# Token pairs 2 to 7 of the middle stage placed between the first chunk of shared-expert products

## The chip, the core and the metric

The kernel runs on one core of a Trainium2 chip. The core has five engines, each with its own queue of instructions that it works through in order: TensorE (PE, matrix products; PEld is its loading of the stationary operand), VectorE (DVE), ScalarE (ACT), GpSimd (POOL) and SyncE (SP, which here only issues transfers). They meet by semaphores. The metric is the device time of one execution in microseconds.

## What is computed

One transformer block on 2048 tokens (2 sequences of 1024) of width 512, in float32:

```
mod = (silu(c) @ wmod)                       # sa, ca, ga, sb, cb, gb: rows of 512 per sequence
x1  = x + ga * (attention(norm(x)*(1+ca)+sa) @ Wproj.T + bproj)
h2  = norm(x1) * (1 + cb) + sb
p   = softmax(h2 @ Wr);  topw, topi = top_k(p, 4);  topw = topw / sum(topw)
shared = (silu(h2 @ Wsg) * (h2 @ Wsu)) @ Wsd * sigmoid(h2 @ Wse)      # 1408 hidden columns
expert e of 32: y = (silu(xe @ Wg[e]) * (xe @ Wu[e])) @ Wd[e]         # 352 hidden columns, at most 64 tokens
out = x1 + gb * (shared + sum over the 4 chosen experts of topw * y)
```

A token's place among the 64 of an expert is its running count over all earlier tokens, so the router has to see the tokens in order, and no expert's tokens are complete before the last token is routed.

## The kernel before, in words

Three parts follow one another. **Prologue and attention** (up to 671 us of the span) leave the attention's context, transposed, in HBM (`ctx_t`). They are the same in both kernels but for a small detail: before, the second norm's table `1 + cb` is made on POOL in the middle stage, and the gate row `gb` is stored twice.

**The middle stage** (`middle`) goes over 8 pairs of token tiles (a pair is 2 x 128 tokens; r is 0 or 1 within it). For pair i: SP loads the context (`load_ct`) and x (`load_xt`); ACT and DVE split the context into a high and a low part (`split`, `low_ct`: `ct_h`, `ct_l`); PE multiplies it by the split Wproj into `ps_y` (`project`, 12 products of 128x512 and the bias); DVE gates it, adds x, stores `x1` and takes the norm's statistics (`residual`); POOL raises the variance to the power -1/2 (`rsqrt`, L1107); DVE makes `h2` (`modulate`); PE transposes it (`transposes`) and ACT copies it out twice (`copies`); PE multiplies by the router's weights (`logits`); DVE takes the maximum (`router_max`), ACT the exponentials (`exps`), DVE the top four, their weights and the places in the experts (`route`, with a small product on PE in its middle, `positions`); POOL sends each token's row to its four experts in HBM by 8 indirect transfers a pair (`send_rows`, L911: 4 choices x 2 tiles). All are in a loop of three unrolled ends and a hardware loop; on POOL the power for pair i+1 stands ahead of the sends of tile (i,0), and the sends of tile (i,1) behind it in the next turn.

**The feed-forward** (`ffn`) starts after a barrier of all engines. The 2048 tokens are 4 chunks of 512. A chunk takes 11 steps (j), one for each 128 hidden columns of the shared expert: 12 products for the gate, 12 for the up part, 12 for the down part of the step before, each of 128x512 (`gate_up`, `down`). DVE and ACT split the weights of the step (`split`: `ws_h`, `ws_l`) and the hidden values (`gu`, `gu_h`, `gu_l`). The routed experts run two at a time (16 pairs e) in four stages at "points", two to a step: transpose the tokens, gate and up (32 products), transpose the hidden values, down (12 products in the profile's 128x512 form and the rest). Tables at the top of `ffn` set the points: 6 expert pairs in chunk 0, 5 in chunk 1, 5 in chunk 2, none in the last. There is one buffer for an expert pair's gate and up weights (`e_gu`, 2816 KB), one for its down weights. In the last chunk POOL fetches the experts' results by 64 indirect transfers (L1617: 16 tiles x 4), and ACT and DVE weigh and add them (`first_row`, `combine`); at each chunk's end DVE gates the four accumulated tiles and adds them (L1841, L1844).

SP works through the feed-forward's transfers in the order written. It first waits until the last of the sends has landed, then issues the first expert pair's tokens and weights.

Of the kernel before, what the change touches and what calls it, by code (L numbers as in the profile page):

```python
# [20 lines left out]
ALU = mybir.AluOpType  # L21
ACT = mybir.ActivationFunctionType
AX = mybir.AxisListType
# [38 lines left out]
def adaln_kernel(nc, x, wqk, wv, wproj, bproj, wr_se, c, wmod, wsh, wgu, wd_a, wd_b, out):  # L62

    mod_rows = nc.dram_tensor("mod_rows", (4, B, D), F32).ap()
    gb_rows = nc.dram_tensor("gb_rows", (CH, D), F32).ap()
# [8 lines left out]
    with ExitStack() as top:  # L74
        ident = top.enter_context(nc.sbuf_tensor("ident", [P, P], F32))


        part = top.enter_context(nc.sbuf_tensor("part", [P, 2, S], F32R))
        wp_raw = part[:].rearrange("p h s -> p (h s)").rearrange("p (k n) -> p k n", k=KT).bitcast(F32)
        prologue_and_attention(nc, x, wqk, wv, wproj, c, wmod, mod_rows, gb_rows, sum_d, inv_d, ctx_t, xe_d,  # L80
                               ident, part)
        slots = top.enter_context(nc.sbuf_tensor("slots", [P, TT, TOPK], U32))
        wtop = top.enter_context(nc.sbuf_tensor("wtop", [P, TT, TOPK], F32))
        gbt = top.enter_context(nc.sbuf_tensor("gbt", [P, B, D], F32))
        with ExitStack() as mid:
            wp_h = mid.enter_context(nc.sbuf_tensor("wp_h", [P, KT, D], F32R))
            wp_l = mid.enter_context(nc.sbuf_tensor("wp_l", [P, KT, D], F32R))
            sgate = mid.enter_context(nc.sbuf_tensor("sgate", [P, TT], F32))
            h2h = mid.enter_context(nc.sbuf_tensor("h2h", [P, KT, T], F32R))
            h2l = mid.enter_context(nc.sbuf_tensor("h2l", [P, KT, T], F32R))  # L90

            first = {
                "w_raw": mid.enter_context(nc.sbuf_tensor("ws_raw", [P, 3, 3 * D], F32)),

                "h2": mid.enter_context(nc.sbuf_tensor("h2", [P, 2, 2, D], F32)),
                "slot_i": mid.enter_context(nc.sbuf_tensor("slot_i", [P, 2, 2, TOPK], U32)),
                "s_sc": [[mid.enter_context(nc.semaphore(f"scattered{q}{r}")) for r in range(2)]
                         for q in range(2)],
                "s_wl": [mid.enter_context(nc.semaphore(f"ws_loaded{n}")) for n in range(3)],
            }  # L100
            middle(nc, x, wp_raw, wp_h, wp_l, bproj, wr_se, mod_rows, ctx_t, x1_d, xe_d,
                   ident, slots, wtop, gbt, sgate, h2h, h2l, wsh, first)
            ffn(nc, first, wp_raw, wp_h, wsh, wgu, wd_a, wd_b, x1_d, res_d, xe_d, ye_d, gb_rows, ident, sgate, h2h, h2l,
                slots, wtop, gbt, out)


def prologue_and_attention(nc, x, wqk, wv, wproj, c, wmod, mod_rows, gb_rows, sum_d, inv_d, ctx_t, xe_d,
                           ident, part):
    with ExitStack() as ctx:
# [8 lines left out]
        prologue(nc, x, wqk, wv, c, wmod, mod_rows, gb_rows, xe_d, ident, hth, htl, v_all, wqk_h, wqk_l)  # L118
# [3 lines left out]
def prologue(nc, x, wqk, wv, c, wmod, mod_rows, gb_rows, xe_d, ident, hth, htl, v_all, wqk_h, wqk_l):  # L122
# [3 lines left out]
    with ExitStack() as ctx:  # L126
# [67 lines left out]
        def _(eng):  # L194
# [23 lines left out]
            gb_v = gb_rows.rearrange("(b r) d -> r b d", b=B)  # L218
            for n in range(CH // B):
                eng.dma_start(gb_v[n], rows[96:96 + B, 1, :]).then_inc(s_rowst, 16)  # L220
            hold(eng, passed, s_rowst, 16 * (4 + CH // B))
# [114 lines left out]
        def _(eng):  # L336
# [26 lines left out]
            def rows_out():  # L363
                eng.wait_ge(s_modk, 2 * KT)
                for n in range(4):
                    cp = eng.tensor_copy(rows[32 * n:32 * n + B, 1, :], ps_rest[32 * n:32 * n + B, :])
                cp.then_inc(s_rows, 1)
# [539 lines left out]
def send_rows(eng, xe_d, first, q, r):  # L907

    for k in range(TOPK):
        index = bass.IndirectOffsetOnAxis(ap=first["slot_i"][:, q, r, k:k + 1], axis=0)  # L910
        eng.indirect_dma_start(out=xe_d, out_offset=index, in_=first["h2"][:, q, r], in_offset=None,  # L911
                               bounds_check=SLOTS - 1, oob_is_err=False).then_inc(first["s_sc"][q][r], 16)


def middle(nc, x, wp_raw, wp_h, wp_l, bproj, wr_se, mod_rows, ctx_t, x1_d, xe_d,
           ident, slots, wtop, gbt, sgate, h2h, h2l, wsh, first):
# [3 lines left out]
    with ExitStack() as ctx:  # L920
        def sb(name, shape, dt=F32):
            return ctx.enter_context(nc.sbuf_tensor(name, shape, dt))

        def sem(name):
            return ctx.enter_context(nc.semaphore(name))

        bp_raw = sb("bp_raw", [1, D])
        bp_h = sb("bp_h", [1, D], F32R)
        bp_l = sb("bp_l", [1, D], F32R)
        one_row = sb("one_row", [1, P], F32R)  # L930
        wrse = sb("wrse", [P, KT, E + 1])
        ga_t = sb("ga_t", [P, B, D])
        cb_t = sb("cb_t", [P, B, D])
        sb_t = sb("sb_t", [P, B, D])
        iota_e = sb("iota_e", [P, 2, TOPK, E])
        slot_a = sb("slot_a", [P, 2, E])
        slot_b = sb("slot_b", [P, 2, E])
        lower = sb("lower", [P, P], BF16)
        ones = sb("ones", [P, P], BF16)
        seen = sb("seen", [P, E], BF16)  # L940
# [955 lines left out]
```

## Time and profile before

| | |
|---|---|
| median of 3 runs | 1377.16 us (1375.76 and 2414.34 the others) |
| the profiled execution | 1374.49 us |
| its span, first to last instruction | 1372.8 us |
| PE busy | 1264.3 us, 92% of the span |
| DVE busy | 751.8 us, 55% |
| ACT busy | 526.1 us, 38% |
| POOL busy | 536.2 us, 39% |
| DMA engines busy, mean of 16 | 46% in all, 151 GB/s |
| mean granted TensorE clock | 0.943 of full speed |

PE's busy share is high all over because its instructions overlap: a 128x512 product lasts 0.39 us in the profile but the next one starts 0.23 us later. At half the clock it lasts 0.63 us and the next starts 0.43 us later. So a stretch is read by the distance of starts, by the granted clock, and by who is waited for. Times in the rows are microseconds from the start of the span.

### The profile page before, as it was taken

What the parts mean: (1) busy time and instruction counts of PE and PEld (TensorE: products, weight loads), DVE (VectorE), ACT (ScalarE), POOL (GpSimd) and SP (SyncE); (2) the same over time, 40 slices, a digit from 0 to 9 for tenths busy, and PEclk for the clock granted to TensorE, in tenths of its full rate; (3) what the DMA queues carried; (4) which work ended last, traced back from release to release, by engine and by line L of the source; (5) the groups of instructions that cost most, each with busy time, mean ns of one, the idle gap of its engine ahead of it and who ended that gap; (6) DMA issues with size and microseconds to landing.
All of it is one profiled execution on the core that took longest, in us unless ns stands there. A gap on an engine that the chain in (4) does not pass through costs nothing. (4 is left out here: it accounts for less than half of the span.)

```text
span 1372.8 us, 17954 instructions
## 1 busy us (share of the span) xinstructions
PE 1264.3 (92%) x6136; PEld 777.5 (57%) x6136; DVE 751.8 (55%) x1365; ACT 526.1 (38%) x913; POOL 536.2 (39%) x343
## 2 busy tenths in 40 slices
PE   4989999999999999999587858999999999999996
PEld 2765555555555555543255645666666666666774
DVE  6528666666666666673269872322423242323898
ACT  2521555555555555566312212222222322222432
POOL 2131566666666666567317662000000000003774
PEclk8996999999999999999787757999999999999998
DMA  6522322323222322230356406767677647664851
GB/s 251 216 62 63 71 69 69 71 69 71 70 70 69 71 69 63 62 90 18 94 158 237 120 16 236 293 254 293 238 281 284 255 199 281 267 249 168 283 171 61
DMA packets 79810, 207.09 MB, mean 151 GB/s; under 512 B 22860, under 2 KB 31692, under 8 KB 74867
## 3 DMA queue, kind: packets, MB, share of 16 engines
q1 hardware_dynamic: 69106, 196.59, 43.2%
q0 software_dynamic: 10624, 9.50, 2.3%
q8 instruction: 43, 0.70, 0.2%
q14 instruction: 37, 0.30, 0.1%
HBM read 164.56 MB, written 41.16 MB: 150 GB/s over the span
## 5 line engine op out<-in xcount | busy, mean ns | idle before, releaser
L643 POOL TENSOR_TENSOR acc<-probs 128x1024 f32<-128x1024 f32 x126 | 298.2, 2386 | 189.4 <-PE ps_o L737 186.3
L842 DVE TENSOR_REDUCE mx<-ps_s 128x1 f32<-128x512 f32 x512 | 317.2, 683 | 89.2 <-PE ps_s L689 87.7
L817 ACT ACTIVATE probs<-ps_t 128x512 f32<-128x512 f32 x512 | 271.3, 599 | 143.6 <-PE ps_t L707 126.7
L689 PE MATMUL ps_s<-stack 96*128 96x512 f32 x512 | 220.6, 453 | 4.9 <-issue 3.6
L707 PE MATMUL ps_t<-stack 98*128 98x512 f32 x512 | 206.8, 415 | 3.1 <-ACT probs L817 3.1
L1609 POOL MEMSET e_gu<- 128x4096 f32 x1 | 3.5, 3527 | 408.3 <-PE ps_m L1662 408.3
L689 PEld LDWEIGHTS ps_s<-stack 96*128 96x128 f32 x512 | 98.1, 196 | 102.1 <-DVE mx L842 62.4
L718 PE MATMUL ps_o<-probs,v_all 128*32 128x512 f32 x1024 | 136.4, 605 | 0.0
L1760 DVE TENSOR_TENSOR ws_l<-ws_raw,ws_h 128x1536 fp32r<-128x1536 f32 x44 | 77.2, 1757 | 107.9 <-ACT ws_h L1705 107.9
L707 PEld LDWEIGHTS ps_t<-stack 98*128 98x128 f32 x512 | 96.3, 190 | 69.8 <-ACT probs L817 41.3
L1643 PE MATMUL ps_acc<-ws_h,wp_h 128*128 128x512 f32 x352 | 121.7, 407 | 3.8 <-DVE wp_h L1825 3.8
L911 POOL DMA_INDIRECT xe_d<-h,slot_i x64 | 74.6, 1166 | 43.2 <-DVE slot_i L1352 20.7
L1662 PE MATMUL ps_m<-e_gu,part 128*64 128x352 f32 x512 | 82.1, 475 | 3.2 <-DMA e_gu<-in_wgu 3.2
L1631 PE MATMUL ps_gate<-h2h,ws_h 128*128 128x512 f32 (+1 forms) x176 | 73.9, 420 | 9.7 <-DVE ws_l L1760 9.7
L1643 PEld LDWEIGHTS ps_acc<-ws_h,wp_h 128*128 128x128 f32 x352 | 66.9, 190 | 22.0 <-issue 7.8
L1705 ACT ACTIVATE ws_h<-ws_raw 128x1536 fp32r<-128x1536 f32 x44 | 65.0, 1480 | 32.4 <-PE ps_acc L1643 16.4
L1631 PE MATMUL ps_up<-h2h,ws_h 128*128 128x512 f32 (+1 forms) x176 | 71.5, 406 | 5.3 <-DVE gu L1822 5.3
L1631 PE MATMUL ps_up<-h2h,ws_l 128*128 128x512 f32 (+1 forms) x176 | 70.9, 403 | 0.0
L1631 PE MATMUL ps_up<-h2l,ws_h 128*128 128x512 f32 (+1 forms) x176 | 70.7, 402 | 0.0
L1631 PE MATMUL ps_gate<-h2l,ws_h 128*128 128x512 f32 (+1 forms) x176 | 70.5, 400 | 0.0
L1631 PE MATMUL ps_gate<-h2h,ws_l 128*128 128x512 f32 (+1 forms) x176 | 70.4, 400 | 0.0
L1822 DVE TENSOR_TENSOR gu<-sil,ps_up 128x512 f32<-128x512 f32 x44 | 30.2, 686 | 73.1 <-PE ps_up L1631 72.7
(194 smaller groups left out, 1867.1 us busy)
## 6 DMA issues: line engine op xcount, KB each, us to landing
e_gu<-in_wgu SPq DMA_DIRECT2D x16, 2816.0 KB, 10.0
ws_raw<-in_wsh SPq DMA_DIRECT2D x44, 768.0 KB, 7.6
stack<-part SPq DMA_DIRECT2D x184, 128.0 KB, 2.4
e_da<-in_wd_a SPq DMA_DIRECT2D x16, 1024.0 KB, 5.6
e_db<-in_wd_b SPq DMA_DIRECT2D x16, 384.0 KB, 6.2
x_sb<-in_x SPq DMA_DIRECT2D x16, 256.0 KB, 4.2
wm<-in_wmod SPq DMA_DIRECT2D x4, 1024.0 KB, 6.6
xe_d<-zero SPq DMA_DIRECT2D x16, 256.0 KB, 8.5
```

Of the source, the lines that this page charges most:

```text
L643: eng.tensor_tensor(acc[:, hd, :], old, new, ALU.add).then_inc(s_add[hd], 1)
L689: eng.matmul(bank(what), stack[0:STACK, u % SLOTS3, hd, qt * P:(qt + 1) * P], stack[0:STACK, u % SLOTS3, 2 + hd, cc * HALF:(cc + 1) * HALF ...
L707: eng.matmul(ps_t[tile % BANKS][:], stack[:, u % SLOTS3, 2 + hd, kt * P:(kt + 1) * P], stack[:, u % SLOTS3, hd, cc * HALF:(cc + 1) * HALF] ...
L718: mm = eng.matmul(ps_o[HN * g:HN * (g + 1), 0, :], v_all[:, QT * (u // NI) + kt, head:head + HN], probs[:, (QT * u + kt) % RING, hd, cc * ...
L817: eng.activation(probs[:, (QT * u + kt) % RING, hd, cc * HALF:(cc + 1) * HALF], ps_t[tile % BANKS][:], ACT.Exp, scale=SCALE).then_inc(s_ex, 1)
L842: eng.tensor_reduce(mx[:, u % 2, at, cc:cc + 1], bank(("S", u, m)), AX.X, ALU.max)\
L911: eng.indirect_dma_start(out=xe_d, out_offset=index, in_=first["h2"][:, q, r], in_offset=None, bounds_check=SLOTS - 1, oob_is_err=False).t ...
L1631: mm = eng.matmul(bank[:], w[:, j % 3, col:col + P], h[:, k, rows(c * HALF, HALF)], start=(k == 0 and m == 0), stop=(k == KT - 1 and m == 2))
L1643: mm = eng.matmul(acc[q][:], g[:, j % 2, q * P:(q + 1) * P], w[:, j % 3, 2 * D:3 * D], start=(j == 0 and m == 0), stop=(j == FT - 1 and m ...
L1662: mm = eng.matmul(bank[CAP * a:CAP * (a + 1), 0:F], e_xt[:, k, CAP * a:CAP * (a + 1)], e_gu[:, part, a, k, :], start=(k == 0), stop=(k == ...
L1705: eng.activation(w_h[:, j % 3], w_raw[:, j % 3], ACT.Copy).then_inc(s_wh, 1)
L1760: eng.tensor_tensor(w_l[:, j % 3], w_raw[:, j % 3], w_h[:, j % 3].bitcast(F32), ALU.subtract).then_inc(s_ws, 1)
```

## The change

Middle stage and feed-forward become one block, `finish`, with no barrier between, and no hardware loop: every step is written out. Its 44 shared steps have three points each, g = 3n after the gate products of step n, 3n+1 after the up products, 3n+2 after the down products of step n-1.

- Pairs 0 and 1, and the projection of pair 2, still come ahead of the first shared product. After that, `logits(1)` stands at point 0 and `positions(0)` at 1, and each of pairs 2 to 7 has a slot of five points, of which three are used: a (project half a pair ahead, transpose, first part of the routing of the pair before), b (transpose, `positions`, second part of the routing), c (`logits`, the other half of the projection, and on DVE the norm of the next pair). Slots begin at g = 3, 8, 13, 18, 23, 28; pair 7's routing ends at g = 35.
- The 16 expert pairs start at points 41, 44, 48, ... 95, that is every 3.6 points, all in chunks 1 and 2. Their four stages stand at successive points. There are two buffers `e_gu`, and two instead of three for the raw shared weights.
- On POOL all 8 sends of a pair stand together, ahead of the power for the pair two later. `h2` has three buffers instead of two.
- The bias is one product of 64 rows instead of two of one row. The table `1 + cb` is made in the prologue. Tables for the second sequence are loaded at point 8 into the buffers of the first.
- In the last chunk four instead of three buffers take fetched rows, and the second half of the last tile's sum stands behind the gating of the accumulated tiles.

```diff
+    SLOT0, SLOT_LEN = 3, 5
+    STARTS = [41 + (54 * e) // 15 for e in range(E // 2)]
+    GOT = 4
+    HALF_AT = [LAST + 4 + (30 * h) // (2 * TT) for h in range(2 * TT)]
...
@@ gpsimd
-            rsqrt(0)
-            def body(i, q, b):
-                if exists(i + 1):
-                    rsqrt(i + 1)
-                if not (isinstance(i, int) and i == 0):
-                    send(i - 1, 1 - q, 1)
-                if exists(i + 1):
-                    send(i, q, 0)
...
+            for i in range(3):
+                rsqrt(i)
+            send(0)
+            for i in range(1, PR):
+                send(i)
+                if i + 2 < PR:
+                    rsqrt(i + 2)
...
@@ tensor
+            def point(g):
+                n, part = slot_at(g)
+                if part == "a":
+                    if n + 1 < PR:
+                        project(n + 1, 0)
+                    transposes(n, 0)
+                if part == "b":
+                    transposes(n, 1)
+                    positions(n - 1)
+                if part == "c":
+                    logits(n)
+                    if n + 1 < PR:
+                        project(n + 1, 1)
+                if g == 0:
+                    logits(1)
+                if g == 1:
+                    positions(0)
+                if g == ROUTE_END + 2:
+                    positions(PR - 1)
+                for e, stage in stages_at(g):
+                    expert(e, stage)
...
+            for n in range(NS):
+                gate_up(n, 0)
+                point(PTS * n)
+                gate_up(n, 1)
+                point(PTS * n + 1)
+                if n >= 1:
+                    down(n - 1)
+                point(PTS * n + 2)
+            down(NS - 1)
...
@@ vector
+            def point(g):
+                n, part = slot_at(g)
+                if part == "a":
+                    if n + 1 < PR:
+                        low_ct(n + 1, 1)
+                    route_first(n - 1)
+                if part == "b":
+                    if n + 1 < PR:
+                        gated(n + 1, 0)
+                        residual(n + 1, 0)
+                        statistics(n + 1, 0)
+                    low(n, 0)
+                    route_second(n - 1)
+                if part == "c":
+                    low(n, 1)
+                    router_max(n)
+                    if n + 1 < PR:
+                        gated(n + 1, 1)
+                        residual(n + 1, 1)
+                        statistics(n + 1, 1)
+                        inverse(n + 1)
+                        modulate(n + 1)
+                    if n + 2 < PR:
+                        low_ct(n + 2, 0)
```

**POOL, middle stage, before.** The first rows of the stage and of its loop (`L911` is a send, `L1107` the power):

```order
L1107 TENSOR_TENSOR rstd<-veps,mhalf 128x2 x2
L911 DMA xe_d<-h,slot_i 2048x512 x4
L1124 TENSOR_SCALAR cb_t<-cb_t 128x512
L1107 TENSOR_TENSOR rstd<-veps,mhalf 128x2
L911 DMA xe_d<-h,slot_i 2048x512 x8
```

**POOL, the same place in the change** (`L1291` is a send, `L1283` the power):

```order
L1283 TENSOR_TENSOR rstd<-veps,mhalf 128x2 x3
L1291 DMA xe_d<-h,slot_i 2048x512 x16
L1283 TENSOR_TENSOR rstd<-veps,mhalf 128x2
L1291 DMA xe_d<-h,slot_i 2048x512 x8
L1283 TENSOR_TENSOR rstd<-veps,mhalf 128x2
L1291 DMA xe_d<-h,slot_i 2048x512 x8
```

The power of pair i+1 stood ahead of the sends of tile (i,0); now the power of pair p+1 stands behind all 8 sends of pair p-1, which the routing releases in the same slot.

**DVE in the change, a slot of chunk 0**: from the router's maximum (`nmax`) over the norm of the next pair (`x`, `stats`, `mv`, `veps`, `h`; `L1634` takes POOL's `rstd`) and the low part of the context two pairs on (`ct_l`) to the shared step's `gu`. The last row of a pair's routing, `L1716 CAST slot_i<-slotf`, which releases the sends, stands a few rows ahead of these:

```order
L1645 TENSOR_REDUCE nmax<-ps_b 128x2
L1601 TENSOR_TENSOR x<-ps_a,ga_t 128x512
L1606 TENSOR_TENSOR x<-x,res 128x512
L1611 BN_STATS stats<-x 128x6
L1617 BN_AGGR mv<-stats 128x2 x2
L1620 TENSOR_SCALAR veps<-mv 128x2
L1629 SCALAR_TENSOR_TENSOR h<-x,mv,cb_t 128x512 x2
L1634 SCALAR_TENSOR_TENSOR h<-h,rstd,sb_t 128x512 x2
L1594 TENSOR_TENSOR ct_l<-res,ct_h 128x512
L1874 TENSOR_TENSOR gu<-sil,ps_up 128x512
```

Before, no shared step's row stood here. Now `ct_l`, for which the next projection waits, and `gu` stand behind the row that waits for POOL.

**ACT in the change, chunk 0**, the exponentials of a pair (`ex`, `ese`) between two shared steps (`sil` and `gu_h` belong to these, `ws_h` is the split of their weights, `ct_h` that of the context):

```order
L1577 ACTIVATE sil<-ps_gate 128x512
L1581 ACTIVATE gu_h<-gu 128x512
L1491 ACTIVATE ct_h<-res 128x512
L1506 ACT_TABLE_LOAD
L1506 ACTIVATE ex,esum<-ps_b,nmax 128x32 x2
L1508 ACTIVATE ese<-ps_b 128x2
L1491 ACTIVATE ct_h<-res 128x512
L1497 ACTIVATE h2t<-ps_b 128x512
L1499 ACTIVATE h2h<-ps_b 128x4x128
L1513 ACTIVATE ws_h<-ws_raw 128x1536
L1577 ACT_TABLE_LOAD
L1577 ACTIVATE sil<-ps_gate 128x512
```

Before, the program had 2 loads of a function table on ACT. Now it has 16: one ahead of the exponentials of each of pairs 1 to 7, and one ahead of the next `sil`.

## Rows read from the trace of the kernel before

**Rows 1.** Busy time by stretch: start:end, length, engines (xcount), PEclk, DMA share, GB/s.

```profile
704.70:828.00 123.30, 88.37 (x403) 66.53 (x403) 103.92 (x336) 32.55 (x87) 77.06 (x66) 0.74 0.45 141
855.00:875.00 20.00, 20.00 (x95) 13.47 (x93) 6.63 (x8) 6.21 (x8) 0.00 (x0) 1.00 0.87 321
855.50:1259.00 403.50, 400.08 (x1912) 266.83 (x1911) 125.37 (x157) 105.90 (x140) 5.34 (x2) 1.00 0.67 254
```

**Rows 2.** The chain that ended last, at the border between the stages.

```profile
837.66 9.94 DMA e_gu<-in_wgu
```

**Rows 3.** The same chain in chunk 1: two shared steps and one expert pair.

```profile
1053.18 3.00 PE ps_gate L1631 x12
1056.17 2.80 PE ps_up L1631 x12
...
1078.75 3.00 PE ps_gate L1631 x12
```

**Rows 4.** The same chain: the last expert pair's down products.

```profile
1253.22 2.73 PE ps_m L1678 x12
```

**Rows 5.** Instructions in order of time, POOL: the first gather and the last.

```profile
1259.80 1.08 POOL L1617 DMA_INDIRECT e_gu<-ye_d,slots  x1 [1.97 <-DMA ye_d<-part]
...
1357.35 1.21 POOL L1617 DMA_INDIRECT e_gu<-ye_d,slots  x1 [0.30 <-issue]
```

**Rows 6.** Instructions in order of time, middle stage and the first shared product.

```profile
697.30 1.41 DVE L1273 SCALAR_TENSOR_TENSOR h<-xhat,rstd,sb_t 128x512 f32<-128x512 f32 x2
701.15 0.50 PE L1135 MATMUL ps_y<-wp_h,ct_h 128*128 128x512 f32 x1
704.79 1.09 PE L1145 MATMUL ps_h<-ident,h 128*128 128x128 f32 x8
706.22 1.97 PE L1154 MATMUL ps_r<-wrse,h2t 128*128 128x33 f32 x16 [0.34 <-ACT h2t L1202]
710.86 0.16 DVE L1300 RECIPROCAL esum<-esum 128x2 f32<-128x2 f32 x1
714.57 0.18 DVE L1330 TENSOR_TENSOR seen<-seen,mask 128x32 bf16<-128x32 bf16 x1 [0.95 <-PE ps_p L1165]
716.38 0.17 DVE L1352 CAST slot_i<-slotf 128x8 uint32<-128x8 f32 x1
826.76 1.28 ACT L1745 ACT_TABLE_LOAD   x1
827.22 0.79 PE L1631 MATMUL ps_gate<-h2h,ws_h 128*128 128x512 f32 x1 [7.63 <-DVE ws_l L1760]
832.74 0.60 ACT L1745 ACTIVATE sil<-ps_gate 128x512 f32<-128x512 f32 x1 [4.70 <-PE ps_gate L1631]
```

**Rows 7.** Instructions in order of time: routing's end, a send, and a power.

```profile
764.23 0.17 DVE L1352 CAST slot_i<-slotf 128x8 uint32<-128x8 f32 x1
765.26 1.28 POOL L911 DMA_INDIRECT xe_d<-h,slot_i  x1 [3.61 <-DVE slot_i L1352]
771.55 0.91 POOL L1107 TENSOR_TENSOR rstd<-veps,mhalf 128x2 f32<-128x2 f32 x1
```

**Rows 8.** Groups by line: operation, count, busy, mean ns, idle before.

```profile
L911 POOL DMA_INDIRECT xe_d<-h,slot_i x64 | 74.6, 1166 | 43.2 <-DVE slot_i L1352 20.7 <-issue 16.8 <-POOLq L920 5.6
L1760 DVE TENSOR_TENSOR ws_l<-ws_raw,ws_h 128x1536 fp32r<-128x1536 f32 x44 | 77.2, 1757 | 107.9 <-ACT ws_h L1705 107.9
L1246 DVE TENSOR_TENSOR x<-ps_y,ga_t 128x512 f32<-128x512 f32 x16 | 10.4, 683 | 14.2 <-PE ps_y L1138 11.5 <-issue 2.6
```

**Rows 9.** Transfers issued, from the page: KB each, us to landing.

```profile
e_gu<-in_wgu SPq DMA_DIRECT2D x16, 2816.0 KB, 10.0
ws_raw<-in_wsh SPq DMA_DIRECT2D x44, 768.0 KB, 7.6
e_da<-in_wd_a SPq DMA_DIRECT2D x16, 1024.0 KB, 5.6
e_db<-in_wd_b SPq DMA_DIRECT2D x16, 384.0 KB, 6.2
```

More of the change, by code:

```diff
@@ L932, in middle @@
[L932 to L940, printed above, removed]
-        ct = sb("ct", [P, 2, KT, P])
-        ct_h = sb("ct_h", [P, 2, KT, P], F32R)
-        ct_l = sb("ct_l", [P, 2, KT, P], F32R)
@@ new lines, in finish @@
+        wsum = mid("wsum", [P, 2])
+        wnorm = mid("wnorm", [P, 2, TOPK])
+        over = mid("over", [P, 2, E])
+        slotv = mid("slotv", [P, 2, E])
+        pick = mid("pick", [P, 2, TOPK, E])
+        slotf = mid("slotf", [P, 2, TOPK])
+        slot_i = mid("slot_i", [P, ROWS, 2, TOPK], U32)
+        early.close()
+        e_gu = [sb(f"e_gu{n}", [P, 2, 2, KT, F]) for n in range(2)]
+        e_da = sb("e_da", [P, 2, 2, D])
+        e_db = sb("e_db", [F - 2 * P, 2, D])
+        e_sil = sb("e_sil", [P, F])
@@ new lines, in _ @@
+            for r in range(2):
+                load_ct(0, r)
+            load_table(0, 0, ga_t, s_ga)
+            for half in range(2):
+                eng.dma_start(bp_raw[32 * half:32 * half + 1, :], bproj).then_inc(s_bp, 16)
+            for r in range(2):
+                load_xt(0, r)
+            for r in range(2):
+                load_ct(1, r)
+            load_table(2, 0, cb_t, s_cs)
+            load_table(1, 0, sb_t, s_cs)
+            load_shared(0)
+            eng.dma_start(wrse[:], wr_se).then_inc(s_wr, 16)
@@ new lines, in _ @@
+            for k in range(KT):
+                eng.activation(wp_h[:, k], wp_raw[:, k], ACT.Copy).then_inc(s_wph, 1)
+            for i in range(2):
+                for r in range(2):
+                    split_ct(i, r)
+            split(0)
+            for r in range(2):
+                copies(0, r)
+            exps(0)
+            for r in range(2):
+                split_ct(2, r)
+            for r in range(2):
+                copies(1, r)
+            for n in range(NS):
+                if n + 1 < NS:
+                    split(n + 1)
+                eng.wait_ge(s_g, n + 1)
+                ge(eng, s_gu, n)
+                eng.activation(sil[:], ps_g[:], ACT.Silu).then_inc(s_sil, 1)
+                point(PTS * n)
+                eng.wait_ge(s_gu, n + 1)
+                ge(eng, s_dn, n - 1)
+                eng.activation(gu_h[:, n % 2], gu[:], ACT.Copy).then_inc(s_guh, 1)
+                point(PTS * n + 1)
+                point(PTS * n + 2)
@@ new lines, in _ @@
+            inverse(0)
+            modulate(0)
+            for r in range(2):
+                gated(1, r)
+            for r in range(2):
+                residual(1, r)
+                statistics(1, r)
+            inverse(1)
+            modulate(1)
+            split(0)
+            for r in range(2):
+                low(0, r)
+            router_max(0)
+            for r in range(2):
+                low_ct(2, r)
+            for r in range(2):
+                low(1, r)
+            eng.wait_ge(s_cst, 8)
```

1377 lines of the change are left out of this document (664 added, 713 removed).

## The prediction, made before the changed kernel was run

> **What bounds the kernel now.** I read four views. First the busy time by stretch [rows 1]. The middle stage, 704.7 to 828.0, has DVE busy for 103.9 of 123.3 us and PE at a mean granted clock of 0.74: DVE's long line of small steps sets the pace there. From 855.5 to 1259 PE is busy 400.1 of 403.5 us at full clock and DVE only 125. So one stretch is DVE's, the next is PE's, and they could share their time.
>
> Second, the chain that ended last. At the border it goes through the last sends into the first expert weights, 9.9 us [rows 2], since SP issues them only after the sends. In the chunks it is all PE. Two shared steps and one expert pair take 1078.75 - 1053.18 = 25.57 us; a group of 12 products takes 2.80, so a shared step is 3 x 2.80 = 8.40 and an expert pair 25.57 - 16.80 = 8.77 [rows 3].
>
> Third, the instructions in order of time. In the last chunk POOL issues 64 gathers without a real pause, from 1259.80 to 1358.56: 98.8 us [rows 5], against 11 x 8.40 = 92.4 of products. So from the end of the last expert pair, 1255.95 [rows 4], the gathers and what follows them set the rest: 1372.8 - 1255.95 = 116.85 us.
>
> Fourth, a check of these prices. From the first shared product, 827.22 [rows 6], to 1255.95 are 428.7 us. In them lie 33 gate, 33 up and 32 down groups, 98 x 2.80 = 274.4, and 16 x 8.77 = 140.3: 414.7. The other 14.0 are half clock at the start, the wait for the first expert weights, and the borders of chunks.
>
> **The change, part by part.** The sum is made for the span, 1372.8, of the profiled execution of 1374.49; the median, 1377.2, is 0.2% above it.
>
> *The first shared product comes earlier.* Before it now stand the work of pairs 0 and 1 and the projection of pair 2. Pair 0 goes as before: its `h2` is ready at 698.7 [rows 6]. The bias is now split in four steps instead of two (about 1 us later). DVE then needs for pair 1 eight operations of 0.69 [rows 8], about 0.5 of small ones, and 1.4 for its last pass: 7, to 707. Then come the weights' low part (1.76, rows 8's second line), two lows of pair 0 and the maximum (1.6), the exponentials and the context's high part on ACT (2), and the low part: 713. Two projections follow, the first partly at half clock (13 x 0.43 = 5.6 at most), the second 3.4: the first shared product at **721**, 106 us earlier. I would believe 715 to 728.
>
> *PE work that moves behind it.* Ten half-pair projections: 704.79 - 701.15 = 3.64 each, less about 0.3 for one bias product, 33.5. Twelve groups of 4 transposes, half of 1.09 and 0.25 that I allow for the change of kind: 0.8 each, 9.6. Seven logits at 1.97 + 0.3: 16.1. Seven `positions`, 0.35 each: 2.5. Together **61.7** [rows 6], all on PE's path since the shared products leave it no room. It was hidden under DVE before.
>
> *DVE and ACT work* that moves there costs nothing as long as PE is the later. In a slot of 5 points PE needs 5/3 x 8.40 = 14.0, two projections 6.7, transposes 1.6, logits 2.3, positions 0.35: 25.0 us. DVE needs 16 for the pair (about 20 operations of 0.69 or less, and 4.75 of routing: 710.86 to 716.55 less a wait of 0.95, rows 6) and 5/3 x 3.14 = 5.2 for the shared steps: 21. ACT needs about 12 with the table loads. By load alone PE stays ahead.
>
> *The order on POOL does not stay hidden.* The power of pair p+1 now stands behind the 8 sends of pair p-1. Those are released by `slot_i`, in part b of the slot; the power is wanted in part c. From `slot_i` to the first send pass 0.9 us [rows 7], 8 sends take 8 x (1.17 + 0.30) = 11.7 [rows 8], the power and its hand-overs 1.0. Then DVE does its last pass, 1.4, and `ct_l`, 0.7, for which PE's next projection waits. That is 15.7 us. Until the next `slot_i` DVE has still to do a routing (4.75), `ct_l`, gate, residual, statistics and a low (5 x 0.69), and the share of the shared steps that does not fall into its wait, about 4.2, with 0.4 for hand-overs: 12.8. One turn is 28.5 against PE's 25.0. There are five such turns, pairs 3 to 7: 5 x 3.5 = **17.5** us of PE waiting, in pieces of 2 to 4 us ahead of projections. Bounds: 0 if the sends fit beside the rest, 30 if two turns' worth of waits add up at each slot.
>
> *Small terms.* After such pauses some products run at half clock, mostly within PE's slack: 3. The border of chunk 0, where pair 7's routing and the gating of four tiles lie together on DVE: 4. The wait for the first experts' tokens: sends of pair 7 end about 23 us after chunk 1 starts, land and are read back 5 later, when PE, 25.2 + 3 into the chunk, is just there: 1. The 9.9 us of expert weights are now loaded ahead, nothing.
>
> *The tail.* The last expert pair still ends at the end of chunk 2 and the 64 gathers follow. The second half of the last tile's sum moves behind the gating, but it is the same work in another order. The fourth buffer helps nothing that POOL waited for. 116.85 stays, give or take 3.
>
> Sum: 721 + 414.7 + 61.7 + 17.5 + 8 = 1222.9; + 116.85 = 1339.8 span; + 1.7 around it = 1341.5 for a profiled execution; the median lay 2.7 above the profiled execution before, of which I take a part: **1342**.
>
> **Rivals.** A measurement of this kernel tells 2%, 27.5 us, from no change: below 1349.7 counts as faster.
>
> *POOL's order is harmless* (the sends overlap more than I think, or DVE gets further ahead). For: in a quiet stretch PE's pauses could be made up, as it has slack elsewhere. Against: rows 7 and 8. 1342 - 17.5 = 1324.
>
> *Table loads on ACT.* Chunk 0 now changes between the exponential and `sil` 14 more times; a load is 1.28 us, and it ran 4.7 us ahead of the `sil` that waited for PE [rows 6]: hidden. If none is hidden: + 14 x 1.28 = 18, 1360, no change. The Trainium skill, ScalarE: Activation LUTs, What ACT_TABLE_LOAD costs, charges 2.66 us for a switch, with 1.38 us of drain, and tells authors to do all of one set before they change. By that rule, and all on the path, it would be 37 us, 1379. The row here shows a load but no drain beside it, and what the engine waits for behind it is PE. I give it some chance because `ws_h`, `gu_h` and the copies for the logits stand in the same queue.
>
> *The clock stays low in chunk 0*, as it was in the middle stage, 0.74 [rows 1]. PE's work there is 92.4 + 61.7 = 154; at 0.74 it takes 208, against 154 + 17.5 + 3: + 34, 1376. Against it: PE now has shared products between the pauses and is idle for a tenth, not a third, of the time.
>
> *The transfers become the bound, and it is slower.* All 16 expert pairs now lie in 58 points, 19.3 steps: 19.3 x 8.40 + 140.3 = 303 us. They bring 16 x (2816 + 1024 + 384 + 2 x 256) KB [rows 9], 77.6 MB; 19.3 shared weights of 0.79 MB, 15.2; residuals, 4.2: 97 MB, 320 GB/s, where the mean of the chunks before was 254 and one stretch of 20 us reached 321 with a DMA share of 0.87 [rows 1]. If the queue gives only 254, the experts take 382 us, + 79: 1421. It decides from 97 MB / (303 + 60) = 267 GB/s downwards, where it is over 2% slower than before. At 300 it costs 20. Against: 321 was reached without a wait of PE, and the gate and up weights now have two buffers, 38 us ahead of their use.
>
> **How the numbers follow.** My forecast, POOL's turn as the bound: 0.50, its own range 1332 to 1352. POOL harmless: 0.15. Table loads at 1360: 0.12. Low clock, 1376: 0.08. Transfers: 0.05 for about 300 GB/s (1362), 0.05 for slower. Delays in the queues that I don't see: 0.05, above 1360. Below 1349.7 lie 0.45 of the first and all of the second, and 0.03 of the rest: 0.63 faster. 0.05 slower. 0.32 within 2%. The range leaves out the lower end of the second case, the low clock and the slower transfers: 1318 to 1367.
>
> **What would show it.** The first shared product (`ps_gate`) at 715 to 728. DVE's `h<-h,rstd,sb_t` waiting for POOL's `rstd` about 5 us in each of five slots, and PE's projections for `ct_l`. Chunk 0 about 170 us from its first product to the first of chunk 1, granted clock above 0.9. Waits of PE for `e_gu`, `e_da` or `ws_l` in chunks 1 and 2 near zero at about 320 GB/s. 117 us from the last expert's down products to the end. I am wrong if the chunk 0 pauses are on ACT, if its clock stays at half, or if PE waits for transfers in chunks 1 and 2.

## The result: 1366.2 us, half a per cent below the kernel before

The changed kernel ran at a median of 1366.24 us over 20 runs, the kernel before in the same rounds at 1375.25; the ratio is 0.9946, with an interval of 0.9928 to 0.9964. Three of the 40 executions took 2414 to 3003 us; the ratio leaves them out, and the medians hardly move without them (1365.85 and 1375.09). So the change gains 9 us, where the forecast of 1342 meant 33. The measured time lies at the very edge of the range, 1318 to 1367, and outside the forecast's own 1332 to 1352. The profiled execution has a span of 1362.2 us against 1372.8. The forecast for the span was 1339.8: 22.4 us are to be found.

The first view is again the busy time by stretch, as in [rows 1]: start:end, length, busy time of each engine, PEclk, DMA share, GB/s.

```profile
722.60:889.00 166.40, 140.51 (x656) 111.14 (x656) 111.04 (x288) 61.59 (x103) 57.91 (x54) 0.94 0.42 140
...
905.00:945.00 40.00, 30.63 (x149) 22.37 (x148) 18.04 (x31) 9.46 (x12) 10.74 (x9) 0.95 0.68 257
945.00:1075.00 130.00, 130.00 (x650) 80.57 (x649) 32.83 (x46) 32.35 (x46) 0.00 (x0) 0.99 0.80 302
...
1098.00:1242.00 144.00, 143.64 (x715) 90.57 (x716) 36.86 (x50) 36.16 (x50) 10.23 (x6) 1.00 0.74 279
1242.00:1362.00 120.00, 92.06 (x375) 72.71 (x374) 94.79 (x126) 34.01 (x45) 70.98 (x61) 0.91 0.48 159
```

In chunks 1 and 2 PE is busy nearly all the time, as it was before; between them it waits once, 2.1 us, for `e_db`. It is not busy all the time in chunk 0 (the first row), at the first border (the second) and in the last chunk. I read these three places in turn.

**Chunk 0.** The waits of PE and of DVE from 722 to 890: who waited for what, us in total, times, longest.

```profile
PE ps_a L1334 <- DVE ct_l L1594: 18.6, 4, 4.9
PE ps_a L1367 <- issue: 3.0, 3, 1.0
PE ps_b L1349 <- DVE h L1634: 3.0, 1, 3.0
```

```profile
DVE ws_l L1720 <- ACT ws_h L1513: 15.5, 7, 4.9
DVE x L1601 <- PE ps_a L1336: 15.3, 5, 3.1
DVE gu L1874 <- PE ps_up L1387: 7.1, 6, 3.5
DVE h L1634 <- POOL rstd L1283: 6.2, 5, 1.6
```

PE's largest wait is the one that was forecast, projections for `ct_l`. DVE's list is less simple: it waits for POOL's `rstd`, but two and a half times as long for PE's projection. One turn on DVE, in order of time (start, us, engine and line, what, and in brackets the idle time before it with what ended it):

```profile
779.35 0.16 DVE L1716 CAST slot_i<-slotf 128x8 uint32<-128x8 f32 x1
...
786.46 0.69 DVE L1601 TENSOR_TENSOR x<-ps_a,ga_t 128x512 f32<-128x512 f32 x1 [3.05 <-PE ps_a L1336]
...
791.86 1.41 DVE L1634 SCALAR_TENSOR_TENSOR h<-h,rstd,sb_t 128x512 f32<-128x512 f32 x2 [0.97 <-POOL rstd L1283]
793.19 0.69 DVE L1594 TENSOR_TENSOR ct_l<-res,ct_h 128x512 fp32r<-128x512 f32 x1
...
803.93 1.76 DVE L1720 TENSOR_TENSOR ws_l<-ws_raw,ws_h 128x1536 fp32r<-128x1536 f32 x1 [4.26 <-ACT ws_h L1513]
...
810.12 0.17 DVE L1716 CAST slot_i<-slotf 128x8 uint32<-128x8 f32 x1
```

From `slot_i` to `slot_i` it is 30.8 us; over four turns (747.70 to 871.23) the mean is 30.9, against 28.5 in the forecast and 25.0 that the forecast counted for PE's own work. Note the place of `ct_l`: ten operations stand between the router's maximum (`nmax`) and it, and the last two of them take POOL's power, which stands behind the sends.

The rest of the turn, on PE and on ACT: the projection that waits for `ct_l`, and the split that waits for PE.

```profile
793.93 0.62 PE L1334 MATMUL ps_a<-wp_h,ct_h 128*128 128x512 f32 x1 [4.59 <-DVE ct_l L1594]
```

```profile
802.41 1.49 ACT L1513 ACTIVATE ws_h<-ws_raw 128x1536 fp32r<-128x1536 f32 x1 [1.74 <-PE ps_acc L1401]
```

**The first border.** SP's queue, in order of time:

```profile
915.02 1.79 SPq L1155 DMA_DIRECT2D res_d<-res  x4
919.25 2.91 SPq L1163 DMA_DIRECT2D res<-x_d  x4
924.63 0.32 SPq L1133 DMA_DIRECT2D part<-xe_d  x1
925.00 0.43 SPq L1141 DMA_DIRECT2D e_da<-in_wd_a  x1
925.47 0.42 SPq L1142 DMA_DIRECT2D e_db<-in_wd_b  x1
925.94 0.43 SPq L1137 DMA_DIRECT2D e_gu<-in_wgu  x1
926.41 0.43 SPq L1129 DMA_DIRECT2D ws_raw<-in_wsh  x1
```

The chain that ended last, there (start, us, what), and the DVE instruction behind it in order of time:

```profile
920.39 4.09 DMA xe_d<-h,slot_i
...
926.41 13.65 DMA ws_raw<-in_wsh
940.08 1.49 ACT ws_h L1513
```

```profile
941.60 1.76 DVE L1720 TENSOR_TENSOR ws_l<-ws_raw,ws_h 128x1536 fp32r<-128x1536 f32 x1 [16.60 <-ACT ws_h L1513]
```

SP waits twice, for the landing of its own stores (until 919.25) and for the last sends (until 924.6). The shared weights of step 15 stand behind both waits and behind 4224 KB of expert weights. They land at 940.08, DVE has waited 16.6 us, and PE has 9.4 idle us in the stretch 905 to 945.

**The last chunk.** The last expert pair's down products end at 1234.28 (forecast: 1222.9), the span 127.9 later (forecast: 116.85). SP's queue:

```profile
1248.75 2.15 SPq L1155 DMA_DIRECT2D res_d<-res  x4
1255.58 1.75 SPq L1163 DMA_DIRECT2D res<-x_d  x4
1257.38 0.93 SPq L1150 DMA_DIRECT2D e_gu<-res_d  x2
```

And DVE, which waits for it:

```profile
1264.17 0.69 DVE L1743 TENSOR_TENSOR part<-part,e_gu 128x512 f32<-128x512 f32 x1 [8.81 <-DMA e_gu<-res_d]
```

The same queue in the kernel before:

```profile
1258.25 1.11 SPq L1545 DMA_DIRECT2D e_gu<-res_d  x2
1268.54 2.09 SPq L1541 DMA_DIRECT2D res_d<-res  x4
1274.98 2.73 SPq L1565 DMA_DIRECT2D res<-x_d  x4
```

There the two loads from `res_d` went 10 us ahead of the stores. The change puts them behind the stores and the reload. It is one of its moves, and neither my section on the change nor the prediction has it.

### The profile page after: what moved, and what is told of

Read it like the earlier page. It is cut to its first block, busy times and chain, and to the rows that moved or that the text cites. A ratio compares the mean times of both kernels' runs of the same rounds, so it can differ in the third digit from the quotient of the medians.

```text
span 1362.2 us, 17373 instructions
## 1 busy us (share of the span) xinstructions
PE 1242.7 (91%) x6120; PEld 766.3 (56%) x6120; DVE 753.5 (55%) x1368; ACT 544.2 (40%) x927; POOL 527.0 (39%) x341
## 4 chain that ended last, share of the span: by engine, by line
PE 28%; DVE 9%; issue 4%; DMA 4%; POOL 3%; ACT 1%; SPq 1%; DVEq 0%; POOLq 0%; ACTq 0%
PE ps_acc L1401 5%; PE ps_up L1387 5%; PE ps_gate L1387 5%; PE ps_b L1436 3%; POOL xe_d L1291 3%; PE ps_a L1422 3%; PE ps_b L1422 2%; PE ps_a L1334 2%; DVE part L1727 2%; DVE ws_l L1720 1%; DMA ws_raw<-in_wsh 1%; DVE part L1739 1%; DVE part L1758 1%; DMA res_d<-res 1%; DVE res L1762 1%
## 5 line engine op out<-in xcount | busy, mean ns | idle before, releaser
L1291 POOL DMA_INDIRECT xe_d<-h,slot_i x64 | 72.4, 1131 | 118.1 <-DVE slot_i L1716 101.0
L1581 ACT ACTIVATE gu_h<-gu 128x512 fp32r<-128x512 f32 x44 | 27.8, 632 | 184.3 <-DVE gu L1874 184.3
L1401 PE MATMUL ps_acc<-ws_h,gu_h 128*128 128x512 f32 x176 | 74.4, 423 | 18.3 <-DVE gu_l L1878 15.9
L1313 POOL DMA_INDIRECT e_gu<-ye_d,slots x64 | 74.2, 1159 | 33.9 <-issue 18.9
L1387 PE MATMUL ps_gate<-h2h,ws_h 128*128 128x512 f32 x176 | 71.9, 409 | 1.4 <-DVE ws_l L1720 1.4
L809 DVE TENSOR_TENSOR part<-ps_s,part 128x512 fp32r<-128x512 f32 x32 | 22.0, 691 | 89.6 <-ACT part L766 89.6
L1387 PE MATMUL ps_up<-h2h,ws_h 128*128 128x512 f32 x176 | 71.3, 405 | 0.0
L1401 PE MATMUL ps_acc<-ws_l,gu_h 128*128 128x512 f32 x176 | 71.2, 405 | 0.0
L1401 PE MATMUL ps_acc<-ws_h,gu_l 128*128 128x512 f32 x176 | 71.1, 404 | 0.0
L1387 PE MATMUL ps_gate<-h2l,ws_h 128*128 128x512 f32 x176 | 68.8, 391 | 0.0
L1387 PE MATMUL ps_up<-h2l,ws_h 128*128 128x512 f32 x176 | 68.8, 391 | 0.0
```

The costliest lines, as they stand in the source:

```text
L1291: eng.indirect_dma_start(out=xe_d, out_offset=index, in_=h2[:, q, r], in_offset=None, bounds_check=SLOTS - 1, oob_is_err=False).then_inc(s ...
L1313: eng.indirect_dma_start(out=got[t % GOT][k], out_offset=None, in_=ye_d, in_offset=bass.IndirectOffsetOnAxis(ap=slots[:, t, k:k + 1], axis=0),
L1387: mm = eng.matmul(bank[:], w[:, n % 3, col:col + P], h[:, k, c * HALF:(c + 1) * HALF], start=(k == 0 and m == 0), stop=(k == KT - 1 and m ...
L1401: mm = eng.matmul(acc[q][:], g[:, n % 2, q * P:(q + 1) * P], w[:, n % 3, 2 * D:3 * D], start=(j == 0 and m == 0), stop=(j == FT - 1 and m ...
```

## The experiments

The theory: the base of the sum (the first product, 414.7 and 61.7) holds, and the missing 22 us lie in the order of the queues at three places, POOL's in chunk 0 and SP's at two borders. The rivals: something else ends these waits, or what is taken away comes back elsewhere; table loads; transfers. Nine more kernels ran. Each ratio is to the kernel before, whose medians beside them were 1373.7 to 1376.0; the changed kernel's ratio is 0.9946. "Below" is a difference of medians.

**1. The power ahead of the sends.**

```diff
             for i in range(1, PR):
-                send(i)
                 if i + 2 < PR:
                     rsqrt(i + 2)
+                send(i)
```

> POOL's order in chunk 0 alone: the power of pair i+2 is issued ahead of the eight sends of pair i, where the changed kernel has it behind them. Nothing else is moved. Theory A (the order costs what the rows of the changed kernel show): DVE's six waits for rstd (6.2 us) and TensorE's five waits for ct_l (22.3 us in sum, longest 5) go, and the projections behind them, at 4.6 to 5.2 us for twelve products, come down towards 2.7 us. The first shared product to the end of chunk 0's part (722.6 to 889.0, 166.4 us) becomes 140 to 151 us, and the whole kernel 15 to 26 us shorter than the changed kernel: 1340 to 1351 us. Theory B (the power is not what ends the slot, DVE's own chain of a slot is): under 3 us, and the waits for ct_l stay over 15 us. Theory C (it is given back): chunk 0 is shorter, but the stretch between pair 7's positions and the first experts grows by the same, since the sends of pair 7 and the stores then end the wait: under 8 us in all.

Measured: 1355.42 us, ratio 0.9876 [0.9848, 0.9903], 10.8 below the changed kernel. Between A and B: DVE's waits for `rstd` are gone and a turn is 28.9 us, but PE still waits.

```profile
PE ps_a L1334 <- DVE ct_l L1594: 13.2, 4, 3.6
```

**2. The shared weights ahead of SP's waits.**

```diff
+                border = n % FT == 1 and n > FT
-                if n + 2 < NS:
+                if n + 2 < NS and (n - 1) % FT != 1 or n == 2:
                     load_shared(n + 2)
-                if n % FT == 1 and n > FT:
+                if border:
                     store_res(n // FT - 1)
+                    load_shared(n + 3)
                     load_res(n // FT)
```

> SP's order alone: at each border between chunks (n = 12, 23, 34) the shared weights of step n+3 are issued right behind the stores of the shared result, ahead of the reload that waits for their landing and, at n = 12, ahead of the wait for pair 7's sends; in the changed kernel they are issued one step later, at 926.41 us at the first border, and land at 940.08. Theory A (the transfer behind SP's wait is what ends the stall): ACT's wait of 11.4 us for ws_raw and DVE's of 16.6 us for ws_h at 940 go, TensorE is at 95% or more from 905 to 945 us (30.6 of 40 us in the changed kernel), and the kernel is 7 to 11 us shorter. Theory B (the experts' own first transfers, e_gu, e_da and e_x, which are issued at 924.6 to 925.9 in either kernel, end the stall): 0 to 3 us.

Measured: 1363.58, ratio 0.9911 [0.9886, 0.9936], 2.7 below the changed kernel, where A expected 7 to 11: its interval overlaps that one's, so this time alone decides nothing. Its profile decides for the place. From 905 to 945 PE is busy 36.85 us in place of 30.63, 92% where A had 95:

```profile
905.00:945.00 40.00, 36.85 (x171) 26.45 (x172) 20.18 (x36) 9.73 (x12) 10.89 (x10) 0.96 0.72 267
```

But chunk 0, which the edit does not touch, was 4.4 us longer in this execution. PE's waits there are the same to 0.1 us; its mean granted clock is 0.91 in place of 0.94. The second border, where the edit moves a transfer too, was 4.5 us longer, with 4.0 us of waiting for `e_db` in place of 2.1; in kernel 4, with the same order there, it was not. Why is not shown.

**3. The rows from `res_d` ahead, as in the kernel before.**

```diff
+                    if n == NS - FT + 1:
+                        eng.wait_ge(s_e1, E // 2 - 1)
+                        for t in range(2):
+                            load_rest(t)
                     store_res(n // FT - 1)
                     load_res(n // FT)
-                if n == NS - FT + 1:
-                    eng.wait_ge(s_e1, E // 2 - 1)
-                    for t in range(2):
-                        load_rest(t)
```

> SP's order in the last chunk alone: the two loads of e_gu from res_d (load_rest 0 and 1), which the first combined rows need, are issued ahead of the third store of the shared result and of the reload that waits for its landing; in the changed kernel they are issued behind them, at 1257.38 us, and land 6.7 us later, and DVE waits 8.81 us for them. Theory A: that wait goes, POOL's gathers (which waited 6.2 us for DVE) start earlier, and the tail from the last expert's product to the end (127.9 us) becomes 119 to 122: 6 to 9 us shorter. Theory B: DVE is then held by the gathers themselves or by its own sums, and the tail loses under 3 us.

Measured: 1359.92, ratio 0.9898 [0.9875, 0.9921], 6.3 below. A holds for the time: step 34 takes 11.5 us in place of 20.3, and 3 us are given back in the next one. The tail is 122.9 us, a little above A's 119 to 122.

**4. The three together.** The three edits above.

> The three orders together (the power first, the shared weights ahead, the rest rows ahead). Theory A (each takes away a stall of its own, one behind another on TensorE's path): the sum of the three, 28 to 40 us: 1326 to 1338 us, about the 1342 us forecast for the changed kernel, or below it. Theory B (they share what they take away: with chunk 0 shorter, the first border comes before its transfers): the three together give less than two thirds of the sum of their single gains.

Measured: 1344.92, ratio 0.978 [0.9755, 0.9805], 21.3 below, against 10.8 + 2.7 + 6.3 = 19.8 for the single ones. They add up, so B fails, but to less than A's 28 to 40. The next limit is in its last chunk, in SP's queue and on ACT:

```profile
1241.88 2.18 SPq L1163 DMA_DIRECT2D res<-x_d  x4
1244.10 0.55 SPq L1238 DMA_DIRECT2D out<-part  x1
```

```profile
1253.15 0.72 ACT L1521 ACTIVATE part<-e_gu,wtop 128x512 f32<-128x512 f32 x1 [3.65 <-DMA out<-part]
```

The first rows' store stands behind the reload, which waits on SP for the landing of its stores.

**5. The context's low part earlier on DVE.** One instruction moved, in the changed kernel.

```diff
                     low(n, 1)
                     router_max(n)
+                    if n + 2 < PR:
+                        low_ct(n + 2, 0)
                     if n + 1 < PR:
                         gated(n + 1, 1)
...
                         modulate(n + 1)
-                    if n + 2 < PR:
-                        low_ct(n + 2, 0)
```

> One instruction of DVE moved in chunk 0, nothing else: the context's low part (ct_l of pair n+2, half 0) stands in part c of a slot right behind the router's maximum, where the changed kernel has it behind the second gating, residual, statistics, inverse and modulation. TensorE has one group of 12 products between the second projection of a pair and the first of the next, which waits for this ct_l (22.3 us in five waits in the changed kernel; 13.2 in four even with the power first). Theory A (DVE's order, not POOL's, holds that projection): the waits for ct_l go, and what was hidden behind them, the transposes' wait for h2, takes a part of them: a slot comes from 30.9 down to 28 or 29, chunk 0 is 8 to 14 us shorter and so is the kernel. Theory B (what ends the slot is the pair's whole chain through POOL's power): the same time is waited at the transposes, 0 to 3 us gained.

Measured: 1345.22, ratio 0.9781 [0.9757, 0.9805], 21.0 below: more than A expected, and as much as the three other edits together. A turn is 25.6 us (four from 744.76 to 847.32), where the forecast counted 25.0 for PE's own work. The waits of PE and DVE from 750 to 870:

```profile
PE ps_b L1349 <- DVE h L1634: 4.8, 4, 3.0
```

```profile
DVE h L1634 <- POOL rstd L1283: 5.9, 4, 1.7
```

POOL's order is unchanged and DVE waits for it as before. But that wait is now in front of the transposes, behind a projection that hides most of it.

**6. No table changes in chunk 0.**

```diff
-                eng.activation(sil[:], ps_g[:], ACT.Silu).then_inc(s_sil, 1)
+                eng.activation(sil[:], ps_g[:], ACT.Exp if n < FT else ACT.Silu).then_inc(s_sil, 1)
```

> Leaves out the changes of ACT's table in chunk 0: the eleven sil of chunk 0 are computed with Exp in place of Silu, so the gate of chunk 0 is not the reference's. Nothing is moved. Theory A (the table loads, seven of 1.28 us in the rows of sil and as many for the exponentials, are hidden behind other engines): under 3 us gained, and the slot stays at 30 to 32 us. Theory B (a load holds up the slot's chain, since the exponentials stand on the way from the logits to the sends): 7 to 18 us gained, in chunk 0.

Measured: 1365.39, ratio 0.994 [0.9915, 0.9965], 0.9 below the changed kernel, which is nothing. ACT has 544.2 - 526.1 = 18.1 us less to do on the page, with 14 instructions fewer (927 to 913), the loads; and `ct_l` is waited for the same 18.6 us. The table loads are hidden here, where PE waits for DVE. Whether they still are in kernel 8, no run shows.

**7. The reload three steps later**, on top of the three edits.

```diff
                     load_shared(n + 3)
-                    load_res(n // FT)
+                if n % FT == 4 and n > FT:
+                    load_res(n // FT)
```

> The three orders together, as in the run before it (1344.9 us, span 1343.2), and the reload of the shared result's buffer from x1, which waits on SP for the landing of the store, issued three steps later in every chunk. In the run before, SP stood in that wait until 1241.9 and issued the first rows' store at 1244.1; it landed 9.0 us later, and ACT's first row of tile 2 waited for it. The steps 34 and 35 took 11.5 and 13.1 us, the later ones 8.5. Theory A (SP's wait ahead of the store is what is left of the tail's loss): these two steps come down towards 8.5 to 10, the kernel is 4 to 8 us shorter: 1337 to 1341. Theory B (DVE's own sums are the bound of the last chunk): under 2 us, and the wait moves to DVE's next operation.

Measured: 1336.93, ratio 0.9718 [0.9696, 0.9741], 8.0 below the three together. A holds for the time, but only in part for its reason. Step 35 comes down from 13.0 to 9.3 us; step 34 stays at 11.5. The profiled executions are 8.0 us apart: 2.7 in the last chunk and 3.7 at the two borders, where the edit also acts, and 3.4 in chunk 0, which it does not touch, less 1.7 by a later start. In chunk 0 PE's waits are the same, and its granted clock is 0.97 in place of 0.94.

**8. All of it:** 7 and 5 in one kernel.

> All of it: the kernel with the reload later, and the context's low part ahead as well. Theory A (DVE's order and POOL's order each hold the slot): with both gone a slot is 25 to 27 us, near the 25.0 of TensorE's own work, chunk 0 is 10 to 16 us shorter than with the power first alone, and the kernel runs at 1323 to 1330 us. Theory B (the pair's chain through gating, statistics, power and modulation is the bound once the power is first): 0 to 4 us below the kernel with the reload later.

Measured: 1320.25, ratio 0.9595 [0.9576, 0.9615]: 46 us below the changed kernel, 4.0% below the one before, the best here. A holds, and more: a turn is 25.1 us. In chunk 0 PE waits for `ct_l` no more, and its clock is 0.99:

```profile
722.80:873.30 150.50, 142.18 (x704) 114.18 (x703) 117.39 (x303) 66.37 (x109) 65.77 (x56) 0.99 0.51 173
```

**9. Half of the gate and up weights.**

```diff
-                eng.dma_start(free[e % 2], wgu[e]).then_inc(s_lgu[e % 2], 16)
+                part = slice(0, 2 * KT * F if e >= 2 else 4 * KT * F)
+                eng.dma_start(free[e % 2][:, part], wgu[e][:, part]).then_inc(s_lgu[e % 2], 16)
```

> Leaves out half of the bytes of the gate and up weights of expert pairs 2 to 15 (1408 KB each in place of 2816, so the products of these experts run on stale weights); nothing is moved in the changed kernel. In chunks 1 and 2 the transfers then bring about 210 GB/s in place of 302 and 279. Theory A (in the changed kernel the transfers are not the bound there, only SP's order at the borders is): steps 15 to 22 and 24 to 33 take the same 105.5 and 135.8 us as before; at the first border, where pair 1's weights are whole, nothing changes; at the second the wait for e_db (8.1 us to landing) shortens and gives up to 2 us: the kernel gains 0 to 3 us. Theory B (the transfers slow the chunks, the rival of the prediction): the two stretches shorten by 5 us or more together.

Measured: 1363.63, ratio 0.9927 [0.99, 0.9953], 2.6 below, within the intervals. The rates fall to 223 and 218 GB/s and the chunks take what they took. PE's wait for `e_db` between them goes from 2.1 to 1.4 us. A holds.

```profile
945.00:1075.00 130.00, 130.00 (x651) 80.51 (x650) 32.47 (x45) 32.29 (x45) 0.00 (x0) 0.99 0.62 223
...
1098.00:1242.00 144.00, 144.00 (x718) 90.94 (x715) 37.31 (x51) 36.43 (x51) 11.21 (x6) 1.00 0.60 218
```

**The stretches side by side.** One milestone is in every trace: the start of DVE's `gu<-sil,ps_up` of each of the 44 shared steps. Between steps 0, 11, 15, 22, 24, 33 and the end of the span lie, in us, one profiled execution each:

```
                       0-11   11-15  15-22  22-24  24-33  33-end
changed kernel         174.9   57.9  105.5   35.8  135.8  122.2
1 power first          166.0   58.2  105.5   36.1  135.8  124.6
2 shared ahead         179.3   51.3  105.5   40.3  135.8  124.0
3 rest ahead           174.8   57.9  105.5   36.5  135.8  117.2
4 the three            169.4   52.1  105.5   36.1  135.8  116.8
5 context ahead        155.5   58.5  105.5   37.4  135.8  123.5
6 no table changes     176.5   58.0  105.5   35.7  135.8  123.0
7 reload later         166.0   50.1  105.5   34.4  135.8  114.2
8 all                  150.7   49.6  105.5   34.0  135.8  114.2
9 half the weights     176.7   58.0  105.5   35.1  135.8  123.1
```

Where PE is the bound, the executions agree to 0.1 us. Chunk 0 of the changed kernel, 3, 6, 9 and 2, which have the same orders there, takes 174.8 to 179.3. The waits are not what differs: PE is idle for 25.9 us of steps 0 to 11 in each of the five. Its busy time goes from 148.8 to 153.4 us for the same instructions, with a mean granted clock from 0.94 down to 0.91. So for chunk 0 PE's idle time compares two orders better than the length does:

```
steps 0 to 11                        PE idle   PE busy       clock
as in the change (5 kernels)         25.9      148.8-153.4   0.91-0.94
power first (1, 4, 7)                19.47     146.5-149.9   0.94-0.97
context ahead (5)                    11.04     144.47        0.98
both (8)                              8.32     142.37        0.99
```

## Why the prediction was wrong

Four steps failed. In chunk 0, the half turn of 12.8 us, in which only DVE's own work was counted (it took 16.2), and with it that the pauses are all POOL's doing. At the first border, the 5 us that did not ask what stands behind SP's waits. In the tail, "the same work in another order" and the gathers as its bound (127.9 in place of 116.85). And the price of the moved work, which was some 10 us too high and hid a part of the rest.

**The sum for PE's work came out right because two errors met.** The first shared product is at 722.6, against 721. From the first shared product to the last expert pair's end, kernel 8 takes 477.6 us; the forecast's 414.7 + 61.7 is 476.4. But these waits are not all gone in kernel 8. The stretch in kernel 8, and then in the changed kernel:

```profile
722.80:1200.40 477.60, 465.75 (x2324) 319.80 (x2323) 218.92 (x460) 151.71 (x228) 89.53 (x72) 1.00 0.69 255
```

```profile
722.60:1234.28 511.68, 474.33 (x2324) 325.19 (x2323) 218.54 (x460) 151.74 (x228) 84.30 (x72) 0.97 0.64 238
```

In kernel 8 PE is idle for 11.9 us of it, 8.3 of them in steps 0 to 11. The moved work was priced too high by about as much. By the distance of starts in the changed kernel and kernel 8, four transposes take 0.41 us (priced 0.8), the logits 1.70 (2.3) and the products of `positions` 0.13 (0.35); the half projections, 3.24 to 3.37, were priced right. That makes about 51 us in place of **61.7**, by my estimate. For transposes and logits I had taken the lengths of rows, which overlap, and added an allowance.

**What stands on top of the base failed.** In the changed kernel PE is idle for 37.4 us of the 511.7, and busy for 8.6 us more than kernel 8 is with the same 2324 products, at a mean clock of 0.97 in place of 1.00. Together that is 46.0, where 17.5 + 8 = 25.5 were priced. The cheaper work hides half of the 20.5 us that were missing, and 9.8 are left to see. By the table, changed kernel less kernel 8, the difference of 34.1 us is 24.2 in chunk 0, 8.2 at the first border and 1.7 at the second.

*Chunk 0, forecast 17.5 + 3: the mechanism was half of what there is.* PE's waits for `ct_l` are 18.6 us, close to the 17.5, but that is luck. From `slot_i` to the projection that waits for `ct_l` I said 15.7; it is 793.93 - 779.35 = 14.6. From there to the next `slot_i` I said 12.8; it is 810.12 - 793.93 = 16.2. I had added up DVE's own work there. But DVE waits 4.26 for `ws_h` in that half, which waits for PE, and PE's twelve products right after the pause take 4.6 in place of 2.7. So the step that failed is "12.8": in a ring of two engines I counted the one and forgot that the other, late by then, still has its share to do. That the whole is POOL's order was wrong as well. By PE's idle time in steps 0 to 11, POOL's order is worth 6.4 us, and 2.7 once DVE's order is mended; DVE's order is worth 14.8, and 11.2 once POOL's is. By the lengths, which hold the clock too, it is 9 and 5 against 19 and 15. My text names `ct_l` as last in DVE's line behind the power; it never asks why it must be there.

*SP's queue at the first border, forecast 4 + 1.* The forecast looked at DVE's gatings and at the experts' tokens, and asked who waits for the wait at the sends. It did not ask what stands behind it in SP's queue. It was the shared weights of step 15: 57.9 us against 49.6 to 52.1 where they go first.

*The tail, forecast 116.85 give or take 3, measured 127.9.* "The same work in another order" was one failing sentence: the order was what changed. The rows from `res_d` go behind the stores on SP, where the kernel before had them first; 8.8 us of DVE's wait. Kernel 3 puts that back, kernel 7 takes the reload's wait away too, and the last stretch falls by 8.0 from the changed kernel to kernel 7. The other failing sentence is that the gathers and what follows them set the rest. That was so before: the last gather is issued 15.5 us ahead of the end. In the changed kernel it is 26.0 us ahead, and in kernel 8, where POOL waits for nothing between its gathers, 24.2:

```profile
1296.10 1.26 POOL L1316 DMA_INDIRECT e_gu<-ye_d,slots  x1 [0.30 <-issue]
```

```profile
1304.10 0.77 PE L1404 MATMUL ps_acc<-ws_h,gu_h 128*128 128x512 f32 x1 [3.89 <-DVE gu_l L1881]
```

From 1214 on, kernel 8's chain that ended last runs mostly from one of DVE's operations to the next, to `gu_l`, PE's last products and the gating. Its tail is 119.9 us, 3 above the forecast, with 64 gathers that are 5.5 us quicker than before (93.3 against 98.8): DVE's own line is the bound of the last chunk there.

So the error, 22.4 us of span, is 1.6 at the start, 9.8 up to the last expert pair (waits and low clock 20.5 too small, work and the rest 10.7 too large) and 11.1 in the tail. The tail is read from one execution of each kernel; the median of kernel 3, 6.3 below, bears it out in size.

**The rivals.** *POOL harmless*: no, but cheaper than forecast. *Table loads*: hidden, by run 6; they were forecast at 1360, near what was measured, and are not its cause. The trace has 1.28 us for a load, ACT has 18.1 / 14 = 1.29 us less for each load left out, and the time moves by 0.9 in 1365. The Trainium skill (ScalarE: Activation LUTs, What ACT_TABLE_LOAD costs) charges 2.66 us for a switch. The trace does not agree with that here. *Low clock in chunk 0*: it was 0.94, not 0.74; it returns to 0.99 once most of the pauses go. *Transfers*: not the bound of chunks 1 and 2 at 302 and 279 GB/s, by run 9.

Kernel 4, with the three queue orders mended, runs at 1344.9, near the 1342. That does not bear the forecast out, since the 1342 holds 17.5 us for POOL's order, which kernel 4 does not have. The chance of 0.05 for "delays in the queues that I don't see" was where the truth lay. It was too small for a change that rewrites four queues' orders.

## What to carry to other kernels

For every wait on a queue engine, write down what stands behind it and when that is needed: kernels 1 and 7 differ in SP's order alone, by 18.5 us. Where two engines hand work to each other in a ring, place each hand-over right where its inputs are ready; one instruction of 0.69 us, ten places later than it could, cost 21 us. Check a sum by its terms, idle and busy time apart: here the total of the base was right to 1.2 us, and its terms were off by 10. And compare the order of a transfer queue before and after a rewrite row by row, also in the parts that "stay the same".

## What the runs showed of the hardware

PE's pauses in chunk 0 cost more than their length. In the turn shown, PE is idle for 4.6 us before 793.93; the stretch before has 1.00, the one that starts with the projection 0.67, a mean over products at 1.2 and at 2.4 GHz, and the twelve products there take 4.61 us:

```profile
785.00:793.90 8.90, 4.34 (x18) 2.84 (x16) 6.02 (x12) 0.00 (x0) 5.60 (x6) 1.00 0.24 75
793.90:799.00 5.10, 5.07 (x14) 3.60 (x15) 3.74 (x19) 1.15 (x2) 0.00 (x0) 0.67 0.45 120
```

So this pause of 4.6 us cost 4.6 + 1.9. Over steps 0 to 11 the same can be seen in kernel 5: PE's idle time falls by 14.8 us and its busy time, for the same instructions, by 4.5, and together that is the 19.4 us. The same kernel can lose more or less by it in one execution than in another: with the same pauses the granted clock was 0.91 to 0.94, and the steps took 174.8 to 179.3 us.

A transfer landed later behind others: 768 KB of shared weights take 7.6 us in the median of [rows 9], and took 13.65 us behind 4224 KB of expert weights issued in the 1.4 us before. That it was the bytes ahead and nothing else, no run separates.
